# One order for the attention steps of layers 2 and 3: turned pairs, outputs and split maxima moved

**Profiler page.** One profiled execution on the slowest core, in us unless ns is written; L12 is line 12 of the kernel. 1 busy time (PEld: TensorE's weight loads), 2 busy tenths in 40 slices (PEclk: granted clock), 3 DMA queues, 4 the chain that ended last, 5 costly groups with the idle time before them and its releaser, 6 DMA issues.

```text
span 400.2 us, 14928 instructions; the slowest of 8 cores (396.6 to 400.2 us)
## 1 busy us (share of the span) xinstructions
PE 351.5 (88%) x5834; PEld 281.9 (70%) x5834; DVE 264.0 (66%) x882; ACT 205.5 (51%) x537; POOL 83.5 (21%) x164
## 2 busy tenths in 40 slices
PE   7889988989979897899999999998778887988796
PEld 6666655678755665689999899766556765756575
DVE  6678987767889887674642623677755547886651
ACT  6334564554644545555656656544345443454364
POOL 5421231132222222120100200111211231221110
PEclk9978999999999999999999999999989999999899
DMA  4452444701455556300000101022220023231100
GB/s 104 107 142 73 96 111 104 187 2 21 91 122 115 153 130 159 119 2 2 2 2 8 33 10 34 21 55 51 52 56 17 3 48 74 49 74 43 41 4 27
DMA packets 61633, 25.47 MB, mean 64 GB/s; under 512 B 50555, under 2 KB 57212, under 8 KB 61564
## 3 DMA queue, kind: packets, MB, share of 16 engines
q1 hardware_dynamic: 60732, 24.26, 25.2%
q10 hardware_dynamic: 832, 0.26, 0.3%
HBM read 10.08 MB, written 0.26 MB: 26 GB/s over the span
## 4 chain that ended last, share of the span: by engine, by line
issue 70%; POOL 14%; PE 8%; ACT 2%; DMA 2%; DVE 2%; SPq 1%; ACTq 0%; POOLq 0%; DVEq 0%
POOL PARTS L552 4%; POOL XB L547 4%; POOL RSTD L541 4%; PE OB L1762 2%; DMA W<-weights 1%; PE MB L1736 1%; ACT PT L1273 1%; PE T L1748 1%; SPq L343 1%; PE A L1553 1%; POOL GATE L622 1%; DMA ROW<-rows 1%; PE A L1529 1%; DVE XN L672 1%; ACT PT L1328 1%
## 5 line engine op out<-in xcount | busy, mean ns | idle before, releaser
L710 DVE TENSOR_REDUCE NEGM<-S 128x4 f32<-128x308 f32 (+1 forms) x144 | 79.2, 570 | 10.9 <-PE S L1613 6.9
L541 POOL TENSOR_TENSOR RSTD<-VE,NHALF 128x1 f32<-128x1 f32 x55 | 30.2, 549 | 179.8 <-DVE VE L666 175.1
L1273 ACT ACTIVATE PT<-T 128x512 f32<-128x512 f32 x72 | 39.1, 594 | 33.6 <-PE T L1648 17.3
L1273 ACT ACTIVATE PTC<-T 77x512 f32<-77x512 f32 x64 | 34.4, 588 | 37.1 <-PE T L1687 36.8
L552 POOL TENSOR_TENSOR PARTS<-QK,PARTS 128x256 bf16<-128x256 f32 x36 | 24.1, 670 | 127.3 <-ACT PARTS L1315 127.3
L717 DVE RECIPROCAL REC<-OB 128x128 f32<-128x128 f32 x32 | 30.5, 954 | 21.1 <-PE OB L1726 20.7
L1328 ACT ACTIVATE PT<-T,COL 128x128 f32<-128x128 f32 x112 | 32.0, 369 | 16.8 <-PE T L1748 16.8
L1280 ACT ACTIVATE XT<-A,COL 128x128 f32<-128x128 f32 x53 | 24.3, 459 | 28.3 <-PE A L1529 28.2
L1762 PE MATMUL OB<-W,PT 128*128 128x128 f32 x264 | 35.6, 278 | 2.8 <-ACT PT L1328 1.3
L1748 PE MATMUL T<-XT,W 128*128 128x128 f32 x272 | 36.6, 278 | 0.0
L1762 PEld LDWEIGHTS OB<-W,PT 128*128 128x128 f32 x264 | 32.1, 192 | 3.8 <-ACT PT L1328 1.6
(11 more groups left out here) (188 smaller groups left out, 676.4 us busy)
## 6 DMA issues: line engine op xcount, KB each, us to landing
QKS<-PARTS SPq DMA_DIRECT2D x212, 64.0 KB, 2.0
W<-weights SPq DMA_DIRECT2D x31, 256.0 KB, 4.1
X<-x SPq DMA_DIRECT2D x1, 320.0 KB, 3.5
ROW<-rows SPq DMA_DIRECT2D x1, 320.0 KB, 3.1
TILE<-tiles SPq DMA_DIRECT2D x1, 320.0 KB, 3.4
QKS<-PARTS ACTq DMA_DIRECT2D x4, 64.0 KB, 2.1
ROW<-rows SPq DMA_DIRECT2D x1, 256.0 KB, 3.0
out<-X SPq DMA_DIRECT2D x4, 64.0 KB, 1.6
```

Source lines behind the costliest of these rows:

```text
L541: nc.gpsimd.tensor_tensor(RSTD[:, p:p + 1], VE[:, p:p + 1], NHALF[:, :], ALU.pow).then_inc(sem["x_rstd"], 1)
L710: nc.vector.tensor_reduce(neg_part(it, 0)[:, u % 2, u // 2:HH:2], S_BANK[u % 2][:, 0:4 * it.keys].rearrange("p (h k) -> p h k", h=4), AX.X ...
L1273: nc.scalar.activation(probs(it)[0:it.keys, 4 * u:4 * u + 4, :].rearrange("p h s -> p (h s)"), banks[u % 2][0:it.keys, :], ACT.Exp, scale= ...
```

**Starting point.**

| | before |
|---|---|
| median of 3 runs | 403.11 us (401.53 to 403.11) |
| the profiled execution | 401.98 us |
| its span on the slowest core | 400.2 us |
| PE (TensorE matmul) busy | 351.5 us, 88% |
| PEld (TensorE weight load) busy | 281.9 us, 70% |
| DVE (VectorE) busy | 264.0 us, 66% |
| ACT (ScalarE) busy | 205.5 us, 51% |
| POOL (GpSimd) busy | 83.5 us, 21% |
| mean granted TensorE clock of the core | 0.983 |

**Reference program.**

```python
x = layernorm(tgt, n1_g, n1_b)
q, k, v = heads(x @ wq), heads(src @ wk), heads(src @ wv)      # src = x, or the context
scores = einsum('bhqd,bhkd->bhqk', q, k) * scale
scores = where(allowed & causal, scores, -big)                 # self attention of layers 2, 3
p = softmax(scores, axis=-1)
tgt = tgt + einsum('bhqk,bhkd->bhqd', p, v) @ wo + bo          # 32 batches of 128 x 128
```

**Change tried.**

`QUADS` holds the steps 32 to 36 and 43 to 48. In them all four engines follow a list of their own, `quad`. The first turned pair of the next item is the last thing that TensorE does in a step, and the second pair of the current item the first. The output projection of the item before comes behind it, so it is always done a step later. Both small subtractions that split the maxima go from VectorE to GpSimd. `probs_times_v` no longer waits for the next item's maxima, and the two tails that follow such steps skip what was already done.

```diff
@@ -375,6 +375,9 @@
         BEHIND = [u + 2 for u in TAILS]
 
 
+        QUADS = [n for n in range(LAST_MOE + 3, N) if item(n).att and item(n + 2).att]
+
+
         def gate_bank(it):
 
             return S_BANK[1] if it.n % 2 else T_BANK[0]
@@ -552,6 +555,12 @@
                 nc.gpsimd.tensor_tensor(PARTS[:, p, 2:6:3, :], QK[:, p, :, :], PARTS[:, p, 1:5:3, :], ALU.subtract)\
                   .then_inc(sem["qk_low"], 1)
 
+            def split_maxima(it):
+                wait(pool, *all_to("max_read", it.n))
+                nc.gpsimd.tensor_tensor(neg_part(it, 1), neg_part(it, 0), neg_upper(it, 0), ALU.subtract).then_inc(sem["m_split"], 1)
+                wait(pool, *all_to("m_split", it.n))
+                nc.gpsimd.tensor_tensor(neg_part(it, 2), neg_part(it, 1), neg_upper(it, 1), ALU.subtract).then_inc(sem["m_parts"], 1)
+
             root(ITEMS[0])
             root(ITEMS[1])
             clear_stack(nc.gpsimd, 2)
@@ -607,6 +616,13 @@
                         gates_bridge()
                     continue
                 new = AFTER.get(n - 1)
+                if n in QUADS:
+                    root(new)
+                    split_maxima(item(n + 1))
+                    add_row(new)
+                    if new.att:
+                        low_parts(new)
+                    continue
                 for it in normalised_in(n):
                     if n != RELIEVED:
                         root(it)
@@ -1119,7 +1135,31 @@
                     top_two(new_v)
                     turned_coefficients(item(n + 3))
 
+            def quad(n):
+                c, d, far, old, new = item(n), item(n + 1), item(n + 2), item(n - 1), AFTER[n - 1]
+                finish(old)
+                for k in range(3):
+                    moments(new, k)
+                if not v_by_scalar(n):
+                    spread_v(AFTER.get(n - 2))
+                row_max(d, 2)
+                normalise(new)
+                row_max(d, 3)
+                reciprocals(c)
+                if new.att:
+                    residuals(new)
+                copy_maxima(d)
+                weigh(c)
+                row_max(far, 0)
+                row_max(far, 1)
+                if n + 1 in TAILS:
+                    row_max(far, 2)
+                    row_max(far, 3)
+
             for n in STEPS:
+                if n in QUADS:
+                    quad(n)
+                    continue
                 if n in TAILS:
                     tail(n)
                     continue
@@ -1314,6 +1354,11 @@
                 wait(act, *all_to("qk_resid", it.n))
                 nc.scalar.activation(PARTS[:, p, 1:5:3, :], QK[:, p, :, :], ACT.Copy).then_inc(sem["qk_mid"], 1)
 
+            def spread_by_scalar(it):
+                act.wait_ge(sem["v_cleared"], 1)
+                wait(act, *all_to("v_psum", it.n))
+                nc.scalar.activation(v_blocks(it), v_product(it), ACT.Copy).then_inc(sem["v_ready"], 1)
+
             def hidden(it, e):
                 func = ACT.Relu if it.layer == 2 else ACT.Gelu
                 if it.kind == "moe":
@@ -1413,7 +1458,7 @@
 
             def tail(n):
                 u, v = item(n), item(n + 1)
-                for k in range(4):
+                for k in range(2 if n - 1 in QUADS else 0, 4):
                     exps(u, k)
                 exps(v, 0, S_BANK)
                 exps(v, 1, S_BANK)
@@ -1426,7 +1471,27 @@
                     hidden(item(n + 2), 0)
                 turned(AFTER[n])
 
+            def quad(n):
+                c, d, new = item(n), item(n + 1), AFTER[n - 1]
+                if n - 1 not in QUADS:
+                    exps(c, 0)
+                    exps(c, 1)
+                exps(c, 2)
+                if v_by_scalar(n):
+                    spread_by_scalar(AFTER[n - 2])
+                exps(c, 3)
+                turned(new)
+                if new.att:
+                    first_parts(new)
+                exps(d, 0)
+                if new.att:
+                    mid_parts(new)
+                exps(d, 1)
+
             for n in STEPS:
+                if n in QUADS:
+                    quad(n)
+                    continue
                 if n in TAILS:
                     tail(n)
                     continue
@@ -1448,10 +1513,7 @@
                 if cur and cur.att:
                     for u in range(0 if n and n != RELIEVED and not kind_is(item(n - 1), "guide") else 2, 4):
                         if u == 2 and v_by_scalar(n):
-                            prev = AFTER[n - 2]
-                            act.wait_ge(sem["v_cleared"], 1)
-                            wait(act, *all_to("v_psum", prev.n))
-                            nc.scalar.activation(v_blocks(prev), v_product(prev), ACT.Copy).then_inc(sem["v_ready"], 1)
+                            spread_by_scalar(AFTER[n - 2])
                         if u == 2 and mid_later(AFTER.get(n - 2)):
                             mid_parts(AFTER[n - 2])
                         exps(cur, u)
@@ -1730,7 +1792,7 @@
 
             def probs_times_v(it, bank=M_BANK):
                 wait(pe, *all_to("v_ready", it.n))
-                wait(pe, *all_to("mT_ready", it.n + 1))
+                wait(pe, *all_to("mT_ready", it.n if it.n in QUADS else it.n + 1))
                 for r in range(4):
                     for j in range(4):
                         last = nc.tensor.matmul(bank[4 * DH * j:4 * DH * (j + 1), S:2 * S], V32[:, it.slot, 4 * j + r, :],
@@ -1988,12 +2050,15 @@
             def tail(n):
                 w, u, v, feed = (item(n + k) for k in (-1, 0, 1, 2))
                 new_u, new_v = AFTER[n - 1], AFTER[n]
-                turned_pair(u, 0)
-                if out_later(w):
-                    project_out(w)
+                if n - 1 in QUADS:
+                    turned_pair(u, 2)
+                else:
+                    turned_pair(u, 0)
+                project_out(w)
                 turn_maxima(v)
                 turned_pair_stacks(v, 0, S_BANK)
-                turned_pair(u, 2)
+                if n - 1 not in QUADS:
+                    turned_pair(u, 2)
                 turned_pair_picks(v, 0, S_BANK)
                 sums(u, 0)
                 sums(u, 1)
@@ -2022,7 +2087,44 @@
                 project_out(v)
                 turn_x(new_v)
 
+            def scores_of(it, u):
+                if it.masked:
+                    scores(it, u)
+                else:
+                    scores_pair(it, u)
+
+            def turned_of(it, u):
+                if it.masked:
+                    turned_scores(it, u)
+                else:
+                    turned_pair(it, u)
+
+            def quad(n):
+                c, d, far, old, new = item(n), item(n + 1), item(n + 2), item(n - 1), AFTER[n - 1]
+                if n - 1 not in QUADS:
+                    turned_of(c, 0)
+                turned_of(c, 2)
+                if old.att:
+                    project_out(old)
+                project_v(AFTER.get(n - 2))
+                scores_of(d, 2)
+                sums(c, 0)
+                sums(c, 1)
+                turn_x(new)
+                sums(c, 2)
+                sums(c, 3)
+                project(new)
+                probs_times_v(c)
+                scores_of(far, 0)
+                turn_maxima(d)
+                turned_of(d, 0)
+                if n + 1 in TAILS:
+                    scores_of(far, 2)
+
             for n in STEPS:
+                if n in QUADS:
+                    quad(n)
+                    continue
                 if n in TAILS:
                     tail(n)
                     continue
```

**Outcome.** The kernel now needs 6.0% more time.

The changed kernel takes 427.21 us (median of 4 runs, 426.32 to 428.89) against 403.1 us: ratio 1.0601, 95% interval 1.0567 to 1.0635. That is 24 us slower. The forecast was 413.5 us in a range of 405 to 420, so the direction was right and the size was less than half.

A forecast was written before the change was run, and what follows sets the result against it. TensorE was taken to set the pace, its new order making each step serial: 1.0 to 1.5 us more over eleven steps, 11 to 17 us, less about 2 for tails. Taken as plus 10.5: 413.5 us, range 405 to 420.

The forecast's parts named there:

- The serial cycle: Each new step, first pair round to next first pair: 9.0 us less some 0.2; cross items, without masks, about 8.3 us.
- The stall ahead of the turn of x: TensorE, output projection to turn of x: chain of 2.95 us with about 1.5 us of filler left, 1.4 us more idle.
- from steps to the total: Whole kernel: 1.0 to 1.5 us a step, 11 to 17 us over eleven steps, tails returning about 2; taken as plus 10.5.
- about 2 us for two tails: The two tails, which find their first pair already done, give back about 2 us.
- The splits on GpSimd: Moving the splits to GpSimd takes some 0.3 us a step from VectorE, which isn't what ends these waits.
- The way to the other side: Old waits for row maxima and late turned pairs vanish, step-start stall stays hidden: 6.4 us a step, about 394 us; faster 0.10.

**Why the prediction had the direction right and the size wrong.**

**Main cause.** TensorE does its list in order, and the change puts the second turned pair straight behind the first one of the step before, with the output projection behind both. Every step then is one serial chain: pair, exponentials, pair, output projection, residual sum, moments, root, normalisation, turn of x, projection, `probs_times_v`, scores, next pair. A masked step takes 9.00 us where one before took 6.9 to 7.6. With the second pair alone put back behind the output projection, the V projection and the scores, the kernel took 409.49 us instead of 427.21, which is 17.7 of the 24 us (some of it by way of the clock, below). The Trainium skill, "TensorE: Matmul & The Clock Gate", section "Step-by-step: what each phase is for", says that the engine pulls only weight loads ahead while matmuls stay in program order; the trace agrees, for the ready output projection stood for 1.57 us behind a pair that waited for ScalarE.

**The serial cycle: held.** The prediction summed the cycle to 9.0 us less about 0.2. Measured were 9.00, 8.69 and 8.70 us. Two terms were off in opposite ways: first pair to second took 2.41 us, not 2.09, since ScalarE's copy of the middle parts (0.41 us) now lies between the two exponentials; output projection to turn of x took 2.62, not 2.95. With the V projection and scores ahead of the second pair but the output projection behind it, the least disturbed cores kept 8.99, 8.73 and 8.70 us a step. For cross items it said about 8.3 us; with TensorE's stalls filled they took 7.8 to 8.5. So it is the chain that costs, not the idle time as such.

**The stall ahead of the turn of x: half held.** The prediction ascribed the wait ahead of the turn of x to the output projection alone. With only that put ahead of the second pair, the kernel took 417.26 us and not the 407 to 413 that this reading gave, because VectorE's new list ties the normalisation to a row maximum of scores that TensorE does late: in that run the root was ready at 352.76 us, the normalisation began at 354.44.

**Failed step: from steps to the total.** The prediction had 11 to 17 us for eleven steps, took back about 2 us for two tails, put nothing down for the clock, and settled on 10.5. With TensorE's stalls filled by idle matmuls the changed kernel takes 420.99 us, 17.1 above the 403.87 of the kernel before beside it, at nearly the same clock. There, by the medians of the eight cores, the eleven steps (the first one of layer 3 taken with the stretch of feed blocks that leads into it) cost 14.4 us more than before: that term held. The two tails take 8.28 and 8.00 us against 6.94 each, so they cost 2.4 us where 2 were to come back. Without the idle matmuls another 6.2 us come on top, the clock. So 10.5 us was low by about 2 us in the choice from its own range, by 4.4 in the tails and by 6.2 in the clock.

**Why the tails gave nothing back.** That they find their first pair done didn't help. With the output projection and the turned maxima put ahead of the second pair in the tails too, they took 9.00 and 9.73 us. The rows point at VectorE: its new list starts the row maxima that the tail's scores wait for 0.19 us behind the weighing, where before they started 0.71 us ahead of it. That is read from rows and wasn't tried by itself.

**Missed term: the clock.** The prediction said that TensorE would stall, and took its later work at full speed all the same. In the step of the changed kernel's slowest core that leads into the cross items, the granted clock falls to its lower level, 1.2 GHz, for some 6 us, after 2 us in which the engine worked for only 0.45; the step takes 10.30 us instead of 8.43. The kernel before already showed it: on six of its eight cores a step around the cross items had a stretch of 2 us granted 0.50 and took about 1 us longer than on the others. Filling the stalls took 6.2 us off the kernel with no change to the order of its real work, and the steps concerned fell from 9.6 to 10.3 us to 7.8 to 8.5. The Trainium skill, "TensorE: Matmul & The Clock Gate", section "A second HAM failure mode: psum-queue depth-cycling", describes frequent short idles between groups of matmuls that make the clock swing between its two levels; the windows agree, with a granted clock of 1.00, 0.77, 0.50, 0.50, 0.53 and 1.00 in stretches of 2 us while no wait of TensorE there was longer than 1.6 us. What decides it isn't shown: masked steps with waits as long kept 1.00 in the changed kernel.

**The splits on GpSimd: held.** The prediction gave them no part in the waits. Put back on VectorE, the kernel took 428.2 us.

**The way to the other side** was that the stall at the step's start stays hidden, at 6.4 us a step and 394 us. No step came near: the least of any masked one is 8.69 us, and 7.03 with the second pair put back behind its fillers.

**What to carry to other kernels.**

Before moving work to the end of one step, look at what then stands next to it: two uses of the same bank back to back expose the consumer between them, and whatever starts the longest chain to the next step (here the output projection) must go ahead of that wait, not behind it. Walk the new cycle once around, through every engine's list, and price it as a chain; filling a gap pays if the filler is a link of that chain (in the one step without an output projection the same fillers did help), or if it keeps the clock up. Price a tail by its own lists, VectorE's too, and when TensorE gets new idle time in every step, add a term for work at the lower clock.

**What the runs showed of the hardware that was not expected.**

- The granted clock fell to 0.50 in steps of the changed kernel in which no single wait of TensorE was longer than 1.6 us. Masked steps with waits as long kept 1.00, yet with the V projection and the scores ahead of the second pair and the output projection behind it, most cores fell there too (10.1 us against 8.7).
- 286 idle matmuls in waits made the kernel 6.2 us faster.
- In the changed kernel, masked steps agree between cores to 0.01 us and one cross step differs by 1.9 us (8.43 to 10.34) where the clock falls. The least value over the cores shows the order's cost only if some core kept its clock: in another cross step the least was 9.26 us, and 7.65 with the stalls filled.
- A subtraction of 128 x 16 took 0.22 us on GpSimd and 0.18 us on VectorE, so a small split costs little on either.
